# Fixed pad rows at the head of each expert's region, and an overlapping last tile

## The edit

The pad rows go to the first 128 rows of every region, at addresses known when the program is built, and SyncE issues them inside `attend`, five in each batch from the second on. The tokens of an expert start behind them. In the table of tiles the start of each tile is limited to the region's filled end less 128, so that an expert's last tile reads rows that the tile ahead has read too (or pad rows, for an expert with under 128 tokens). A fourth row of the table tells how many lanes are read a second time; it is broadcast to all partitions, and at the end of `attend` one VectorE instruction turns it into `twice`, which holds 1 << 20 for such lanes. In every tile of `experts` the pair of weight and target row is no longer copied but taken through a bitwise OR with the tile's column of `twice`, which puts the target of these lanes out of bounds.

```diff
--- before.py
+++ after.py
@@ -115,7 +115,7 @@
             negmax=dram("negmax", [B, 3, NS, P], BF16),
             x1=dram("x1", [B, P, TB, E], F32),
             slots=dram("slots", [PADS + P, ROWW], F32),
-            tiletab=dram("tiletab", [3, P, 2], I32),
+            tiletab=dram("tiletab", [4, P, 2], I32),
             y=dram("y", [NY, E], F32),
         )
         passed = sem("passed")
@@ -126,6 +126,7 @@
             identb = held.enter_context(nc.sbuf_tensor("identb", [P, P], BF16))
             tiles = held.enter_context(nc.sbuf_tensor("tiles", [1, 3, 2 * P], I32))
             ready = held.enter_context(nc.sbuf_tensor("ready", [P, YR], I32))
+            twice = held.enter_context(nc.sbuf_tensor("twice", [P, 2 * P, 2], I32))
             weights = held.enter_context(nc.sbuf_tensor("weights", [P, NE * WE], F32))
             near = weights[:, 0:HP * NEAR_W].rearrange("p (h w) -> p h w", h=HP)
             nearb = weights[:, HP * NEAR_W:TABLES].bitcast(BF16).rearrange("p (t h w) -> p t h w", t=3, h=HB)
@@ -134,8 +135,8 @@
             spare = weights[:, TABLES + 2 * H * S:NE * WE]
             project(nc, a, sc, counts, sem, c1, c2, passed, ident, identb, near, weights[:, 0:2 * TB * S], qs, ks)
             with nc.sbuf_tensor("acc", [P, B, TB, E], F32) as acc:
-                attend(nc, a, sc, c2, c3, passed, ident, identb, near, nearb, qs, ks, tiles, weights, c4["weights"], spare, acc, ready)
-                experts(nc, a, sc, c4, c5, passed, ident, tiles, weights, acc, ready)
+                attend(nc, a, sc, c2, c3, passed, ident, identb, near, nearb, qs, ks, tiles, weights, c4["weights"], spare, acc, ready, twice)
+                experts(nc, a, sc, c4, c5, passed, ident, tiles, weights, acc, ready, twice)
                 combine(nc, a, sc, c5, passed, ident, acc, weights, out)
 
 
@@ -539,10 +540,11 @@
 R_CHOSEN = 27
 R_COUNTED = 34
 R_STEPS = 39
-T_LAST = 19
-
-
-def attend(nc, a, sc, c, r, passed, ident, identb, near, nearb, qs, ks, tiles, weights, weights_in, spare, acc, ready):
+T_LAST = 26
+PAD_BY = 5
+
+
+def attend(nc, a, sc, c, r, passed, ident, identb, near, nearb, qs, ks, tiles, weights, weights_in, spare, acc, ready, twice):
 
 
     with ExitStack() as es:
@@ -589,11 +591,12 @@
         first_row, nil = rt("first_row", [P, NE]), rt("nil", [P, NE])
         h = [pr[u] for u in range(2)]
         sg = [pr[2 + u][:, 0, :] for u in range(2)]
-        padrow, padidx = rt("padrow", [P, ROWW]), rt("padidx", [P, NE], I32)
+        padrow, step_ = rt("padrow", [P, ROWW]), rt("step", [P, NE])
         held, ends, ntile, nti = rt("held", [P, NE]), rt("ends", [P, NE]), rt("ntile", [P, NE]), rt("nti", [P, NE], I32)
         index, ind, ind2 = rt("index", [P, 2]), rt("ind", [P, 2, NE]), rt("ind2", [P, 2, NE])
         ring = rt("ring", [P, YR])
-        num, start, tab_i = rt("num", [P, 2]), rt("start", [P, 2]), rt("tab_i", [P, 3, 2], I32)
+        num, start, tab_i = rt("num", [P, 2]), rt("start", [P, 2]), rt("tab_i", [P, 4, 2], I32)
+        seen, lane = rt("seen", [P, 2 * P], I32), rt("lane", [P, 1])
 
         sp_ = [ps(f"s{i}", [P, S]) for i in range(3)]
         st_ = [ps(f"st{i}", [P, S]) for i in range(3)]
@@ -610,13 +613,6 @@
         for n in range(1, B):
             pieces += [("up", n, 0), ("down", n - 1, 0), ("up", n, 1), ("down", n - 1, 1)]
         pieces += [("down", B - 1, 0), ("down", B - 1, 1)]
-
-        def pad(eng, experts):
-
-            with eng.Fori(experts.start // 4, experts.stop // 4) as e4:
-                for e in range(4):
-                    at = eng.value_load(padidx[0:1, bass.ds(e4 * 4 + e, 1)], min_val=0, max_val=PADS - P)
-                    eng.dma_start(sc["slots"][bass.ds(at, P), :], padrow[:, :]).then_inc(r["pads"], 16)
 
         @block.sync
         def _(sp):
@@ -663,6 +659,11 @@
                 residual(n)
                 if n >= 1:
                     store(n - 1)
+                if n == 1:
+                    sp.wait_ge(r["padrow"], 1)
+                    sp.dma_start(sc["slots"][PADS:PADS + P, :], padrow[:, :]).then_inc(r["dummy"], 16)
+                for e in range(PAD_BY * (n - 1), min(PAD_BY * n, NE)) if n >= 1 else ():
+                    sp.dma_start(sc["slots"][e * REG:e * REG + P, :], padrow[:, :]).then_inc(r["pads"], 16)
                 if n + 2 < B:
 
                     sp.wait_ge(c["st"].sem, c["st"].value(n, CH))
@@ -679,16 +680,13 @@
                     sp.wait_ge(c["onp"].sem, c["onp"].value(B - 1))
                 sp.dma_start(weights[:, part], a["experts"][:, part]).then_inc(weights_in, 16)
             store(B - 1)
-            sp.wait_ge(r["padrow"], 1)
-            sp.dma_start(sc["slots"][PADS:PADS + P, :], padrow[:, :]).then_inc(r["dummy"], 16)
             sp.wait_ge(r["end"], T_LAST)
             sp.dma_start(sc["tiletab"].rearrange("w p c -> p w c"), tab_i[:, :, :]).then_inc(r["tab"], 16)
-            pad(sp, range(NE // 2))
             sp.wait_ge(r["tab"], 16)
-            sp.dma_start(tiles[:, :, :], sc["tiletab"].rearrange("w p c -> (w p c)").rearrange("(o w i) -> o w i", o=1, w=3)).then_inc(r["tiles"], 16)
-            pad(sp, range(NE // 2, NE))
+            sp.dma_start(tiles[:, :, :], sc["tiletab"][0:3].rearrange("w p c -> (w p c)").rearrange("(o w i) -> o w i", o=1, w=3)).then_inc(r["tiles"], 16)
+            sp.dma_start(seen[:, :], sc["tiletab"][3].rearrange("p c -> (p c)").rearrange("(o i) -> o i", o=1).to_broadcast([P, 2 * P])).then_inc(r["tiles"], 16)
             sp.wait_ge(c["x1_out"].sem, c["x1_out"].value(B - 1))
-            sp.wait_ge(r["tiles"], 16)
+            sp.wait_ge(r["tiles"], 32)
             sp.wait_ge(r["dummy"], 16)
             sp.wait_ge(r["pads"], 16 * NE)
 
@@ -831,8 +829,7 @@
                 e3 = lambda ap: ap.rearrange("p (o e) -> p o e", o=1).to_broadcast([P, 2, NE])
                 i3 = lambda ap: ap.rearrange("p (c o) -> p c o", o=1).to_broadcast([P, 2, NE])
                 v.wait_ge(r["r"].sem, r["r"].value(B - 1))
-                step(lambda: v.tensor_scalar(padidx[:, :], carry[:, :], -1.0, None, ALU.add))
-                step(lambda: v.scalar_tensor_tensor(held[:, :], carry[:, :], -1.0, regions[:, :], ALU.add, ALU.subtract))
+                step(lambda: v.scalar_tensor_tensor(held[:, :], carry[:, :], -float(P + 1), regions[:, :], ALU.add, ALU.subtract))
                 step(lambda: v.tensor_scalar(nti[:, :], held[:, :], float(P - 1), None, ALU.add))
                 step(lambda: v.tensor_scalar(nti[:, :], nti[:, :], 7, None, ALU.logical_shift_right))
                 step(lambda: v.tensor_copy(ntile[:, :], nti[:, :]))
@@ -846,7 +843,15 @@
                 step(lambda: v.tensor_sub(start[:, :], index[:, :], start[:, :]))
                 step(lambda: v.tensor_scalar(start[:, :], start[:, :], float(P), None, ALU.mult))
                 step(lambda: v.scalar_tensor_tensor(start[:, :], num[:, :], float(REG), start[:, :], ALU.mult, ALU.add))
-                step(lambda: v.tensor_scalar(tab_i[:, 0, :], start[:, :], float(PADS), None, ALU.min))
+                step(lambda: v.memset(step_[:, NE - 1:NE], float(PADS)))
+                step(lambda: v.tensor_sub(step_[:, 0:NE - 1], carry[:, 1:NE], carry[:, 0:NE - 1]))
+                step(lambda: v.tensor_tensor(ind2[:, :, :], ind[:, :, :], e3(step_[:, :]), ALU.mult))
+                step(lambda: v.tensor_reduce(num[:, :], ind2[:, :, :], X, ALU.add))
+                step(lambda: v.tensor_scalar(num[:, :], num[:, :], carry[:, 0:1], -float(P + 1), ALU.add, ALU.add))
+                step(lambda: v.tensor_scalar(start[:, :], start[:, :], float(P), None, ALU.add))
+                step(lambda: v.tensor_tensor(num[:, :], start[:, :], num[:, :], ALU.min))
+                step(lambda: v.tensor_sub(tab_i[:, 3, :], start[:, :], num[:, :]))
+                step(lambda: v.tensor_scalar(tab_i[:, 0, :], num[:, :], float(PADS), None, ALU.min))
                 step(lambda: v.tensor_scalar(ready[:, :], ring[:, :], ends[:, NE - 1:NE], None, ALU.add))
                 step(lambda: v.tensor_scalar(ready[:, :], ready[:, :], 3, None, ALU.logical_shift_right))
                 step(lambda: v.tensor_scalar(ready[:, :], ready[:, :], 1.0, 16.0, ALU.max, ALU.mult))
@@ -915,6 +920,8 @@
                         what, b, i = pieces[k - 1]
                         if what == "up":
                             gate_hidden(b, i)
+                v.wait_ge(r["tiles"], 32)
+                v.tensor_scalar(twice[:, :, 1], seen[:, :], lane[:, 0:1], float(1 << 20), ALU.is_gt, ALU.mult).then_inc(r["end"], 1)
 
             for j in range(NH2):
                 row_max(0, j)
@@ -922,11 +929,11 @@
                 if j == NH2 + 2:
                     split_max(0, 0)
                 row_max(0, j)
-            v.wait_ge(r["init"], 11)
+            v.wait_ge(r["init"], 13)
             v.wait_ge(r["once"], 6 * 16)
             v.tensor_copy(before[:, :], before32[:, :]).then_inc(r["init"], 1)
```

(15 more changed lines are left out.)

## What the kernel has to compute

```python
x = x + xattn(layernorm(x), ctx)              # x: (8, 512, 256), 16 heads
x = x + ffn(layernorm(x))
# ffn, T = 4096 tokens, 32 experts, 6 of them chosen for each token
scores = sigmoid(xf @ gate.T)
topk_idx = top_k(masked(scores + bias), 6)
tw = 2.5 * scores[topk_idx] / sum(scores[topk_idx])
combine = zeros((T, 32)).at[arange(T)[:, None], topk_idx].add(tw)
for e in range(32):
    g, u = xf @ gu[e][:128].T, xf @ gu[e][128:].T
    routed += combine[:, e:e+1] * (silu(g) * u @ dn[e].T)
shared = (silu(xf @ sg.T) * (xf @ su.T)) @ sd.T
out = x + routed + shared
```

## The kernel as it stood

| what | before |
|---|---|
| median of 3 runs | 1280.38 us (1279.89 to 1281.26) |
| profiled execution: its own time, its span | 1281.8 us, 1279.8 us |
| PE, DVE, ACT, POOL busy | 88%, 63%, 47%, 51% of the span |
| last matmul of `attend` ends, first transpose of `experts` starts | 804.75 us, 825.30 us |
| steady `experts` tile | 1.62 us, PE busy 98.7 of 100 us |
| first load of `y` for `combine` issued | 1197.36 us |

### Profiler output for the unedited kernel

One profiled execution on the slowest core, in us unless ns is written; L12 is line 12 of the kernel. 1 busy time (PEld: TensorE's weight loads), 2 busy tenths in 40 slices (PEclk: granted clock), 3 DMA queues, 4 the chain that ended last, 5 costly groups with the idle time before them and its releaser, 6 DMA issues. The chain is left out here.

```text
span 1279.8 us, 23836 instructions
## 1 busy us (share of the span) xinstructions
PE 1128.7 (88%) x5707; PEld 663.0 (52%) x5708; DVE 803.5 (63%) x2054; ACT 595.3 (47%) x1471; POOL 655.8 (51%) x679
## 2 busy tenths in 40 slices
PE   4589565999999999999997999399999999999876
PEld 1355311344434343434343465288888788888632
DVE  4466265988898989898951444055555555555766
ACT  1345221667666666666676332144444444444300
POOL 0001020436268888888888776055555555555500
PEclk9889755999999999999999999699999999999989
DMA  6968986838284949484421775485555555555798
GB/s 150 174 217 272 255 106 96 99 56 116 45 119 117 164 115 162 122 154 120 107 106 63 316 315 191 139 308 174 171 162 169 171 168 165 167 169 169 259 359 341
DMA packets 121235, 219.07 MB, mean 171 GB/s; under 512 B 19577, under 2 KB 94928, under 8 KB 117988
## 3 DMA queue, kind: packets, MB, share of 16 engines
q1 hardware_dynamic: 96972, 157.36, 50.6%
q0 software_dynamic: 19968, 56.67, 12.3%
q10 hardware_dynamic: 4224, 4.19, 0.9%
HBM read 126.77 MB, written 95.56 MB: 174 GB/s over the span
## 5 line engine op out<-in xcount | busy, mean ns | idle before, releaser
L701 DVE TENSOR_REDUCE at_nm<-at_s 128x1 f32<-128x512 f32 x512 | 325.3, 680 | 82.9 <-PE at_s L1130 79.3
L941 ACT ACTIVATE at_pr<-at_st 128x512 f32<-128x512 f32 x512 | 283.4, 598 | 171.0 <-PE at_st L1144 147.8
L1465 POOL DMA_INDIRECT y<-ex_y,ex_wi x224 | 220.3, 983 | 193.3 <-issue 112.3
L1051 POOL TENSOR_TENSOR at_pr<-at_pr,weights 128x436 f32<-128x436 f32 (+1 forms) x192 | 214.4, 1121 | 143.9 <-ACT at_pr L941 141.6
L1557 PE MATMUL ex_up<-weights,ex_xT 128*128 x896 | 235.7, 386 | 5.6 <-issue 5.5
L1130 PE MATMUL at_s<-weights 96*128 96x512 bf16 x512 | 205.0, 406 | 37.6 <-PEq L242 15.0
L1071 POOL DMA_INDIRECT slots<-rt_rows,rt_slots x192 | 189.5, 987 | 57.6 <-issue 44.9
L1144 PE MATMUL at_st<-weights 111*128 111x512 bf16 x512 | 193.8, 386 | 14.3 <-DVE rt_carry L928 13.5
L1557 PEld LDWEIGHTS ex_up<-weights,ex_xT 128*128 128x128 f32 x896 | 168.2, 192 | 41.1 <-issue 19.9
L1486 ACT ACTIVATE ex_sg<-ex_up 128x128 f32<-128x128 f32 x224 | 62.1, 277 | 210.5 <-PE ex_up L1557 210.5
L1164 PE MATMUL at_o<-at_pr,at_vt 128*32 128x512 f32 x1024 | 136.7, 606 | 9.4 <-POOL at_pr L1051 9.4
(11 more groups left out here) (165 smaller groups left out, 1251.0 us busy)
## 6 DMA issues: line engine op xcount, KB each, us to landing
ex_x<-slots SPq DMA_DIRECT2D x224, 160.0 KB, 2.4
weights<-parts SPq DMA_DIRECT2D x192, 128.0 KB, 7.6
weights<-y SPq DMA_DIRECT2D x16, 1536.0 KB, 13.5
parts<-pr_parts SPq DMA_DIRECT2D x8, 1536.0 KB, 5.6
weights<-in_experts SPq DMA_DIRECT2D x8, 1536.0 KB, 22.1
slots<-rt_padrow SPq DMA_DIRECT2D x33, 160.0 KB, 1.8
pr_x<-in_x SPq DMA_DIRECT2D x8, 512.0 KB, 7.9
pr_cT<-in_ctxT SPq DMA_DIRECT2D x8, 512.0 KB, 8.1
```

The lines of the kernel that those rows point to most:

```text
L701: v.reduce_max(nm[:, j:j + 1], sp_[j % 3][:, :], X, negate=True).then_inc(c["mx"].sem, 1)
L941: s.activation(pr[k % 4][:, j, :], st_[m % 3][:, :], ACT.Exp).then_inc(c["ex"].sem, 1)
L1051: g_.tensor_tensor(pr[k % 4][:, :, lo:hi], pr[k % 4][:, :, lo:hi], near[:, h_:h_ + 2, at:at + hi - lo], ALU.mult).then_inc(c["mul"].sem, 1)
L1465: g.indirect_dma_start(sc["y"], bass.IndirectOffsetOnAxis(ap=wi[u][:, 1:2].bitcast(U32), axis=0), y[u % YR][:, :], None, bounds_check=NY - ...
```

## Forecast, written ahead of the run

TensorE was taken to bound the kernel on both sides of the change, with 20.54 us idle between the blocks. The sum was 1280.4 - 17 - 1.5 + 0.5 = 1262.4 us, 1258 to 1268 in 8 of 10 cases.

## On the chip

Change in run time: -0.98%.

The changed kernel takes 1268.13 us (median of 4 runs, 1267.35 to 1268.65), the kernel before 1280.76 us beside it. The ratio is 0.9902 with a 95% interval of 0.9884 to 0.9919, a gain of 12.6 us (10.4 to 14.9), where 18 us were forecast. The profiled execution took 1267.35 us, its span is 1265.2 us. The profiled execution of the kernel before took 1281.8 us, 1.0 us more than the median of its runs, so the two traces lie somewhat further apart than the medians.

A forecast was written before the change was run, and what follows sets the result against it.

The forecast's parts named there:

- the block ends when the last scatter has landed: End of attention block: 2 to 2.5 us for that, 1 us more to the next block; loads near 806 us, 17 us earlier.
- TensorE's clock: First 9 us of the experts: after idle time of some 4 us instead of 20, a higher clock, counted as 1.5 us.
- The longer table: Seven more small VectorE steps net, about 0.2 us each; may hold up the shared expert by half a microsecond.
- The pads inside the batches: Moved pads take SyncE about 6 us in an attention batch and delay the row maxima's transfer, but nothing waits.
- The OR in every tile: In each experts tile, the OR costs what the copy did plus some register work; the period of 1.62 us stays.
- The rival: Register work exceeds the slack by 0.3 us; VectorE paces tiles at 1.72 us, 224 tiles give back 22 us: 1285 us; slower 0.04.

## Review

### Why the prediction had the direction right and the size wrong

**The main cause.** The change made the kernel 12.6 us faster (1280.76 to 1268.13 us) because the pad writes no longer hold up the end of the attention block; it did not make it 18 us faster because GpSimd's drain at the end of the block, 7.92 us long in both kernels, ended last as soon as the pads were gone. With the drain left out of the changed kernel alone, TensorE's idle time between the blocks fell from 11.0 to 4.1 us and the kernel took 1261.7 us, beside 1279.1 us of the kernel before on that chip; with it left out of the kernel before, nothing changed (ratio 1.0008, 0.9995 to 1.0021).

**The step that failed: "the block ends when the last scatter has landed".** The prediction held that nothing but the last scatter's data would hold up the block once the pads were gone, and got loads 17 us earlier. The data was in time: in the changed kernel GpSimd branched out of its waits at 801.9 us, 2.5 us after the last scatter began. But then it drained until 810.0 us. The term was 17 us and measured 9.5. The drain could be seen in the trace of before, in the view of the line that opens the block, from 805.6 to 813.6 us. It is in neither the busy times nor the timeline of GpSimd, as it counts as no work. With the drain left out, the idle time shrank by 16.4 us against the kernel before, so the size of the term without the drain was right to within a microsecond. That was in part luck: what ended last then was not the scatter but ScalarE's last copy and its drain, at 803.9 us, while GpSimd had branched out of its waits at 802.8 us.

**TensorE's clock.** The prediction counted 1.5 us, because a shorter idle time should leave the clock higher. In every trace TensorE restarted at a granted clock of 0.50, the 1.2 GHz level: the clock went back to 1.00 6.9 us after the first transpose in the kernel before, after 20.5 us without a matmul, and 7.4 us after it in the changed kernel, after 11.0 us without one. Even a gap of only 4.1 us, with the drain left out, did not keep it up: it fell 2.9 us after the last matmul and was back 5.6 us after the first transpose. The kernel before without the drain took 5.3 us for that after a gap of 20.7 us, so the shorter gap bought nothing. From the first transpose to the first load of `y` the experts took 372.06 us before and 371.83 after: the term was worth 0.2 us.

**The longer table.** The prediction gave it half a microsecond. The last matmul of `attend` came 592.6 us after the first of the batches in both kernels. In the other traces it came after 592.0 us in the kernel before and 593.0 and 593.2 us in the changed one, so these runs can tell half a microsecond neither from nothing nor from one.

**The pads inside the batches.** The prediction said that SyncE would need 6 us in a batch and that nothing would wait. Nothing waited, but five pads took 2.75 us. The 6 us are what five of them took before (19.44 us for 16), where each address was read from a table first. That reading was about half of the price: 32 writes at fixed addresses, put back to the end of the block, took SyncE 21.2 us instead of 40.7, and the kernel took 1268.8 us. So the prediction took the move for the cause, and the fixed address alone would have done most of it. With the pads put back in this way the idle time is 8.9 us shorter than before, of the 9.5 us of the whole change. In the kernel's time the shares are less sharp: the ratio was 0.9933 (0.9909 to 0.9957) with the pads put back and 0.9902 (0.9884 to 0.9919) with them in the batches.

**The OR in every tile.** It was forecast to cost nothing, and it cost nothing: 0.16 us instead of the copy's 0.17, 0.23 us of slack behind it, and the 224 tiles took no longer. The rival, that VectorE becomes the pace of the tile and the kernel takes 1285 us, did not happen.

**What stays open.** The idle time explains 9.5 of the 12.6 us, and the interval of the gain begins at 10.4 us. Between the two traces the rest lies ahead of the attention batches (2.4 us) and behind the first load of `y` (2.5 us). The last stage varies that much whatever the kernel (79.05 to 82.4 us in five traces); the start was shorter in all three traces of the changed kernel than in both of the kernel before (209.8 to 210.0 against 211.2 and 212.1 us), and no run shows why, or ties it to the change. Without these microseconds the forecast would have missed by more: its main term was 7.5 us too large and its clock term 1.3 us, but the time came out only 5.7 us above the 1262.4 us forecast. Nor did any run show what sets the length of the drain: it took 7,916 ns wherever it was left in at the end of the attention block, and 1,035 ns at the end of the experts in the same traces.

### What to carry to other kernels

When a wait is to be taken away at a barrier, list what every engine does up to the barrier, with the instructions that count as no work: the view of the line that opens the block shows the drains. The gain ends at whatever of that list ends next, drains included, and not at the last piece of work. And when many small transfers stand in a row, look at what the issuing engine does between two of them before moving them: here the address, not the data, was the price that could be saved. Where GpSimd already waits for its transfers by semaphore, as here, its drain at the end of a block is a candidate to be left out. That pays only where the drain ends last: it was worth 6.9 us of idle time in the changed kernel and nothing in the kernel before. In the kernel's time that was 7 us (1261.7 us against the 1268.8 us measured beside it, with the drain and with the pads at the end of the block).

### What the runs showed of the hardware

- GpSimd's drain behind 192 indirect scatters took 7,916 ns in three traces, to the nanosecond, though it began at 805.6, 802.1 and 803.4 us, 2.9 us after the end of the last scatter's row in the kernel before and 1.8 us after it in the changed one; behind 224 indirect stores, at the end of the experts, it took 1,035 ns:

```profile
L1389 POOLq DRAIN  x1: 1035/1035/1035, 1222.3 to 1222.3; - x1
```

- Issuing a direct write of 160 KB took SyncE 0.33 us before (median) and 0.46 us inside the batches, but a write cost it 1.2 to 1.3 us in all when each address was read from a table (19.44 and 21.28 us for 16), 0.55 us at fixed addresses inside a batch, and 0.66 us at fixed addresses at the end of the block, where the DMA engines were 98% busy.
- After 4.1 us without a matmul TensorE restarted at a granted clock of 0.50, as it did after 11.0 and 20.5 us.
